# Turning activations with transposing DMA transfers in SBUF instead of TensorE transposes and bank copies

### Which function is being tuned?

```python
# x: (16, 2048, 1024); 2 sequences for each core
xn = _layernorm(x, axis=-1)
# linear attention with decay, weights out of a basis of 128
scores = jnp.einsum('btc,bsc->bts', queries, keys) * decay_weights   # keys later than the query
s = retrieved @ o_w.T * out_scale
# feed-forward with ternary weights and 8-bit activations
h = bit_linear(xn, w1)                   # 1024 -> 4096, act_quant(xn) @ weight_quant(w1).T
h = depthwise_conv1d(h, conv_w, conv_b)  # 3 taps along the sequence
h = silu(h)
g = silu(bit_linear(h, w2))              # 4096 -> 1024
x = x + s * g
```

### Which lines change?

The 32 TensorE transposes and four ScalarE copies of a group are replaced by four transposing DMA transfers from SBUF to SBUF, each of 128 tokens by 1024 features in bf16 (256 KB). ScalarE queues two of them for the normalized tokens behind step 13 of the phase before, and two for the quantized tokens in step 8. Semaphores `nT` and `qT` count 16 for each transfer and take the place of `pT` and `te`; waits that kept a bank's users apart through `te` now wait for the bank's other readers.

```diff
         def f1(p, m):
             k = 16 * p + m
             if m == 0:
-                t.wait_ge(S["te"], 4 * p + 4)
+                t.wait_ge(S["qT"], 32 * (p + 1))
...
             if tl == 0:
-                t.wait_ge(S["te"], min(4 * (i + 3) + 4, 4 * NG))
+                t.wait_ge(S["ue"], min(2 * (i + 3) + 2, 2 * NG))
+                t.wait_ge(S["su"], min(2 * (i + 3) + 2, 2 * NG))
...
-            if has_e and m == 1:
-                t.wait_ge(S["xn"], 4 * e + 2)
-                if e:
-                    t.wait_ge(S["te"], 4 * e)
+            if has_e and m == 3:
+                t.wait_ge(S["nT"], 32 * (e + 1))
                 if p == 0:
                     t.wait_ge(S["scb"], 1)
                 if p >= 3:
                     t.wait_ge(S["sx"], done + 1)
-                turn(xnb, 1, psG, 0)
-            if has_e and m == 2:
-                t.wait_ge(S["xn"], 4 * e + 4)
-                if p >= 3:
-                    t.wait_ge(S["sx"], done + 2)
-                turn(xnb, 0, psH, 1)
-            if has_e and m == 3:
-                t.wait_ge(S["te"], 4 * e + 2)
                 if e:
+                    t.wait_ge(S["ue"], 2 * e)
+                    t.wait_ge(S["su"], 2 * e)
...
-            if has_e and m == 12:
-                t.wait_ge(S["xq"], 2 * e + 1)
-                t.wait_ge(S["ue"], 2 * e + 1)
-                t.wait_ge(S["su"], 2 * e + 1)
-                turn(xqb, 1, psH, 2)
-            if has_e and m == 13:
-                t.wait_ge(S["xq"], 2 * e + 2)
-                t.wait_ge(S["ue"], 2 * e + 2)
-                t.wait_ge(S["su"], 2 * e + 2)
-                turn(xqb, 0, psG, 3)
...
         def quant_x(e, tl):
             if e:
-                v.wait_ge(S["pT"], 4 * e)
+                v.wait_ge(S["qT"], 32 * e)
...
-                    s.wait_ge(S["pT"], 4 * (e - 1) + 2)
+                    s.wait_ge(S["nT"], 32 * e)
...
-        def turned(e, k):
-
-            tl = 1 - k % 2
-            dst = xqT[e % 2] if k >= 2 else xnT
-            s.wait_ge(S["pT"], 4 * e + k + 1)
-            copy(dst[:, :, tl * 128:(tl + 1) * 128],
-                 bf(psH if k in (1, 2) else psG).rearrange("p (a q) -> p a q", a=DCK)
-                 ).then_inc(S["te"], 1)
+        def turn_n(e):
+
+            s.wait_ge(S["xn"], 4 * e + 4)
+            if e:
+                s.wait_ge(S["pXB"], e)
+            for tl in range(2):
+                s.dma_start(out=xnT[:, :, tl * 128:(tl + 1) * 128],
+                            in_=xnb[:, tl, :], transpose=True).then_inc(S["nT"], 16)
+
+        def turn_q(e):
+
+            s.wait_ge(S["xq"], 2 * e + 2)
+            if e >= 2:
+                s.wait_ge(S["pf1"], 16 * (e - 1))
+            for tl in range(2):
+                s.dma_start(out=xqT[e % 2][:, :, tl * 128:(tl + 1) * 128],
+                            in_=xqb[:, tl, :], transpose=True).then_inc(S["qT"], 16)
...
                 if has_e:
-                    if m in (1, 2):
-                        turned(e, m - 1)
...
-                    if m in (12, 13):
-                        turned(e, m - 10)
+                    if m == 8:
+                        turn_q(e)
...
                 if 0 <= p + 2 < NG and 10 <= m < 14:
                     norm(p + 2, 1 - (m - 10) // 2, (m - 10) % 2 == 1)
+                    if m == 13:
+                        turn_n(p + 2)
```

More of the change, by code:

```diff
@@ L174, in build_nc @@
              "fin", "acc",
-             "pcst", "pm", "pf1", "pcv", "pf2", "pT", "pXB", "pSB", "pAM",
+             "pcst", "pm", "pf1", "pcv", "pf2", "nT", "qT", "pXB", "pSB", "pAM",
              "pRB", "pV1", "pV0", "pU", "ps",
-             "acol", "amsk", "w1s", "ws2", "w2s", "xn", "te", "xbe", "scb", "rbe",
+             "acol", "amsk", "w1s", "ws2", "w2s", "xn", "xbe", "scb", "rbe",
              "abs", "v1e", "v0e", "ue", "sb", "sil", "gate",
@@ L307, in tensor_program @@
         t.wait_ge(S["cst"], 1)
[L309 to L316, removed]
         def f1(p, m):
@@ L415, in misc @@
                 t.wait_ge(S["ws2"], 16)
-                t.wait_ge(S["te"], 4 * e + 2)
+                t.wait_ge(S["ue"], 2 * e - 1)
+                t.wait_ge(S["su"], 2 * e - 1)
                 t.matmul(out=psH[:, 0:16], lhsT=onem[:, :], rhs=sums[:, 1, :],
@@ L421, in misc @@
                 t.wait_ge(S["amd"], i + 1)
-                if has_e:
-                    t.wait_ge(S["te"], 4 * e + 2)
-                elif p >= 3:
+                if p >= 3:
                     t.wait_ge(S["sx"], done + 2)
+                else:
+                    t.wait_ge(S["ue"], 2 * e - 1)
+                    t.wait_ge(S["su"], 2 * e - 1)
                 o = psH[:, 0:512].bitcast(F16)
@@ L479, in misc @@
                          stop=True).then_inc(S["pU"], 1)
-            if has_e and m == 12:
-                t.wait_ge(S["xq"], 2 * e + 1)
-                t.wait_ge(S["ue"], 2 * e + 1)
-                t.wait_ge(S["su"], 2 * e + 1)
-                turn(xqb, 1, psH, 2)
-            if has_e and m == 13:
-                t.wait_ge(S["xq"], 2 * e + 2)
-                t.wait_ge(S["ue"], 2 * e + 2)
-                t.wait_ge(S["su"], 2 * e + 2)
-                turn(xqb, 0, psG, 3)
             if p == -1 and m == 15:
                 t.wait_ge(S["sum1"], 16)
-                t.wait_ge(S["te"], 4)
+                t.wait_ge(S["ue"], 2)
+                t.wait_ge(S["su"], 2)
                 t.matmul(out=psG[:, 0:16], lhsT=onem[:, :], rhs=sums[:, 0, :],
```

### What did one profiled run look like?

The page is one execution under the profiler, slowest core; times in us unless marked ns, Lnnn a source line. Parts: engine busy times, 40 slices in busy tenths (PEclk is TensorE's granted clock), DMA queues, the critical chain, the costliest instruction groups (busy, mean ns, idle before and its releaser), DMA issues.

```text
span 1340.2 us, 24902 instructions; the slowest of 8 cores (1330.3 to 1340.2 us)
## 1 busy us (share of the span) xinstructions
PE 1182.4 (88%) x8666; PEld 836.1 (62%) x8666; DVE 879.0 (66%) x1294; ACT 666.3 (50%) x1097; POOL 179.0 (13%) x381
## 2 busy tenths in 40 slices
PE   0236577689999999999999999999999999999997
PEld 0124366567777777777777777777777777776543
DVE  3878868874857575666657484857575755646664
ACT  1247788744554545454545454454545454433530
POOL 0001903020202020110201020202020200000000
PEclk9997799889999999999999999999999999999999
DMA  8826723401010101010101101010101000000102
GB/s 246 272 105 222 280 90 135 185 17 64 33 64 33 56 9 64 33 64 33 64 33 41 56 33 64 33 64 33 64 17 60 22 33 32 33 32 33 64 36 75
DMA packets 23449, 97.94 MB, mean 73 GB/s; under 512 B 2848, under 2 KB 5536, under 8 KB 17952
## 3 DMA queue, kind: packets, MB, share of 16 engines
q1 hardware_dynamic: 23328, 96.35, 20.9%
HBM read 79.56 MB, written 16.78 MB: 72 GB/s over the span
## 4 chain that ended last, share of the span: by engine, by line
PE 79%; DVE 8%; issue 4%; ACT 4%; DMA 3%; POOL 1%; SPq 1%; DVEq 0%; ACTq 0%; POOLq 0%
PE psE L361 16%; PE psF L361 16%; PE psA L328 16%; PE psB L328 15%; PE psC L347 6%; PE psD L347 6%; DVE sb_raw L527 1%; DMA sb_raw<-w2r 1%; DMA sb_raw<-w1r 1%; ACT sb_raw L811 1%; PE psH L313 1%; DVE sb_sums L598 1%; PE psG L313 1%; DVE sb_bst L549 1%; DVE sb_qs L687 1%
## 5 line engine op out<-in xcount | busy, mean ns | idle before, releaser
L361 PE MATMUL psE<-sb_w2q,sb_h 128*128 128x512 fp8e4 x1024 | 388.2, 379 | 7.5 <-ACT sb_g L900 4.2
L361 PE MATMUL psF<-sb_w2q,sb_h 128*128 128x512 fp8e4 x1024 | 388.2, 379 | 0.0
L328 PE MATMUL psA<-sb_xqT,sb_w1q 128*128 128x256 bf16 x2048 | 256.2, 281 | 22.2 <-DVE sb_w1q L527 18.6
L328 PE MATMUL psB<-sb_xqT,sb_w1q 128*128 128x256 bf16 x2048 | 253.5, 279 | 21.5 <-DVE sb_w1q L527 19.0
L328 PEld LDWEIGHTS psA<-sb_xqT,sb_w1q 128*128 128x128 fp8e4 x2048 | 205.1, 101 | 76.0 <-issue 24.9
L328 PEld LDWEIGHTS psB<-sb_xqT,sb_w1q 128*128 128x128 fp8e4 x2048 | 203.9, 100 | 74.1 <-issue 23.7
L862 ACT ACTIVATE sb_h<-psD,sb_convb 128x256 f16<-128x256 f32 x256 | 107.8, 474 | 232.6 <-PE psD L347 232.6
L862 ACT ACTIVATE sb_h<-psC,sb_convb 128x256 f16<-128x256 f32 x256 | 107.7, 474 | 215.6 <-PE psC L347 215.6
L640 DVE TENSOR_TENSOR sb_h<-psB,sb_scolb 128x512 f16<-128x512 f32 x128 | 88.5, 691 | 140.7 <-PE psB L328 140.7
L687 DVE TENSOR_TENSOR sb_qs<-sb_h,sb_rb 128x1024 f32<-128x1024 f16 x128 | 156.4, 1222 | 21.3 <-ACT sb_rb L811 12.6
L361 PEld LDWEIGHTS psE<-sb_w2q,sb_h 128*128 128x128 f16 x1024 | 100.4, 98 | 110.1 <-issue 13.9
(11 more groups left out here) (130 smaller groups left out, 1106.5 us busy)
## 6 DMA issues: line engine op xcount, KB each, us to landing
sb_raw<-w2r SPq DMA_DIRECT2D x26, 1024.0 KB, 6.2
sb_xin<-x SPq DMA_DIRECT2D x16, 1024.0 KB, 4.9
sb_raw<-w1r SPq DMA_DIRECT2D x16, 1024.0 KB, 16.7
sb_xres<-x SPq DMA_DIRECT2D x32, 512.0 KB, 4.0
out<-sb_g SPq DMA_DIRECT2D x32, 512.0 KB, 2.9
sb_basis_f<-basis SPq DMA_DIRECT2D x1, 512.0 KB, 8.6
sb_basisT_f<-basisT SPq DMA_DIRECT2D x1, 512.0 KB, 8.6
sb_coef_f<-qc SPq DMA_DIRECT2D x1, 128.0 KB, 3.1
```

The lines of the kernel that those rows point to most:

```text
L328: mm = t.matmul(out=psAB[m % 2][:, cc * 256:(cc + 1) * 256], lhsT=w1q[:, 2 * m + cc, dk, :], rhs=xqT[p % 2][:, dk, :], start=(dk == 0), st ...
L361: mm = t.matmul(out=bank[:, 0:512], lhsT=ring[i % 3][:, c, 1 + tl * 128: 129 + tl * 128], rhs=w2q[:, c, o:o + 512], start=(c == 0), stop=( ...
```

### What were the times without the change?

| | |
|---|---|
| time, median of 3 runs | 1342.27 us (1341.99 to 1344.89) |
| profiled execution: its own time | 1341.77 us |
| its span on the slowest core (core 4) | 1340.2 us |
| TensorE (PE) busy in the span | 1182.4 us (88%) |
| VectorE (DVE) busy | 879.0 us (66%) |
| ScalarE (ACT) busy | 666.3 us (50%) |
| GpSimd (POOL) busy | 179.0 us (13%) |
| hardware DMA queue, share of 16 engines | 20.9% |
| chain that ended last | PE 79%, DVE 8%, issue 4%, ACT 4%, DMA 3% |

### What was predicted before the run?

The prediction took TensorE to bound the kernel from 300 to 1165 us. Removing 49 transpose blocks of 0.45 us saved 22.0 us, with nothing for earlier ones or added transfers: 1342.3 - 22.0 = 1320.3 us; predicted 1321, within 1314 to 1365 us.

### What happened to the run time?

Change in run time: +0.31%.

The change takes 1346.7 us (median, 1343.28 to 1351.02) where the kernel before took 1343.0 us beside it: a ratio of 1.0031, 95% interval 1.0019 to 1.0043. It is slower by about 4 us, where 22 us less were forecast.

The account below looks back on a forecast made before the run.

Parts of the forecast that it names:

- TensorE's clock, a rival: Part of the experiments' rival: a lower TensorE clock eats the gain, leaving 1335 us or above; no chance given.
- The claim that the transfers land in time: Saturated stretch: 64 transfers of 256 KB land before being read, about 26 us (normalized) or 35 us (quantized) after queueing.
- a slack of six steps: Normalized tokens, queued in step 13, read in step 3 of the next group: about 26 us, 16 matmuls a step.
- The way named for the other side: Saturated groups: queueing a pair holds ScalarE 7 us; 26 holds cost 70 us, about 1390 us; chance of slower 0.26.
- the prediction's price: Saturated groups: each 7 us ScalarE hold exceeds one step of slack by about 2.7 us; 26 holds cost 70 us.

### Why was the prediction wrong?

**The main cause.** The transposing transfers of the first groups run beside the loads of the weights. The second transfer of the very first pair landed after 39.8 us, where it takes 2.9 us with those loads held back, and it held VectorE for 22.9 us ahead of the sums that scale the first weights. The whole first layer started 24.8 us later (VectorE moved its first bank out at 119.5 instead of 94.7 us, median of the cores; below, this is the first eviction). That ate the gain of the steady groups. With groups 0 to 3 turned by TensorE as before and only groups 4 to 15 by transfers, the kernel took 1320.2 us, a ratio of 0.9847 (0.9831 to 0.9864) to the kernel before; with all groups by transfers the ratio is 1.0031. The difference, 1.84% or about 25 us, is what the first four groups' transfers cost, less whatever their removed transposes gave back.

TensorE's clock, a rival that no run tried by itself, does not carry the loss: from 300 to 1165 us it is granted in full (1.00, 2.4 GHz) in both kernels, and 24.8 of the 26.5 us lost by the fourth group's first eviction are lost before the first layer starts. From 150 to 300 us its mean is lower after than before (0.76 against 0.87 on the slowest cores, a mix of 1.2 and 2.4 GHz; TensorE was busy for 97 and 109 of these 150 us). Whether the remaining 1.7 us hang on that or on the transfers of groups 1 to 3 is not shown.

**The gain was sized right.** The prediction counted 49 blocks of eight transposes, 0.45 us each, in the stretch where TensorE never idles: 22.0 us, for a sum of 1320.3 us. A steady group became 1.8 us shorter (71.4 to 69.6 us), four blocks of 0.45 us; the twelve groups 4 to 15 alone gave 1.53%, 20.5 us. That the measured 1346.7 us of the whole change lies inside the predicted range of 1314 to 1365 us is luck: the only way to a longer time that the prediction named, holds of ScalarE in the saturated groups, cost nothing (see below).

**The step that failed** is the one that set the early part to zero: the 120 transposes before 300 us "lie in stretches where TensorE idles, and I give them nothing". It gave the removed transposes no gain there, which no run tried by itself, and their replacements no cost, which was wrong: that cost is the 25 us above. The claim that the transfers land in time was worked out with the DMA share of the steady stretch, 0.13, a slack of six steps, and one megabyte load that landed in 4.9 us. The first pair is issued at 37 us. The window of before from 30 to 80 us has a DMA share of 0.81 (the number before the last):

```profile
30.00:80.00 50.00, 7.79 (x50) 4.91 (x50) 40.22 (x35) 15.59 (x22) 3.87 (x20) 1.00 0.81 276
```

And beside the load of 4.9 us the page of before has the first weights' loads, of the same size, at 16.7 us (median from issue to landing):

```profile
sb_xin<-x SPq DMA_DIRECT2D x16, 1024.0 KB, 4.9
sb_raw<-w1r SPq DMA_DIRECT2D x16, 1024.0 KB, 16.7
```

There is no slack of six steps there either: the next reader of `xnT` stood ready at once. The longest wait is TensorE's, 57.5 us, and TensorE has nothing else to do then; it matters since VectorE's work is in a fixed order. VectorE computes one attention product of the first group before the remaining sums of the weights, so a late `xnT` stops the sums. Behind the sums stand the scale, the quantization and the first matmul.

**The first pair alone, and what hides behind it.** With that one pair put back on TensorE, and the other 62 transfers kept, the kernel took 1329.6 us (ratio 0.9909, 0.9895 to 0.9924): 1.22%, some 16 of the 25 us. The other third shows as soon as the first pair is gone. The first group's quantized pair, which in the change was issued after the loads had ended and landed in 2.8 us, is then issued at 57 us among the loads; it holds ScalarE for 12 us and the first eviction comes at 100.1 us, 5.4 us later than before. By the fourth group's first eviction the delay is 8.1 us (321.7 against 313.6 us); that the rest of it comes from the transfers of groups 1 to 3 is read from these times and was not tried by itself. The reverse kernel, with only the first group by transfers and the other fifteen turned by TensorE, took 1363.0 us (ratio 1.0161, 1.0146 to 1.0176), 21.6 us over before: one group of sixteen carries nearly the whole loss.

**Contention, not the transposing.** With the weights' loads held until the first pair had landed, each of its transfers took 2.9 us. The page of the change says the same without an experiment (transfers, median us from issue to landing):

```profile
sb_xnT<-sb_xnb ACTq DMA_TRANSPOSE x32, 7.1
sb_xqT<-sb_xqb ACTq DMA_TRANSPOSE x32, 2.8
```

The normalized ones take longer, for ScalarE's last normalization releases both these transfers and the next load of 1 MB, and the two meet in each steady group. In the last group, which has no such load left, the normalized ones too land in 2.8 and 2.9 us.

**The way named for the other side** was that issuing a pair holds ScalarE, and that what goes over one step of 4.3 us would cost time. (The rows named for the step show 4.57 us with a block of transposes in it; 71.4 us for 16 steps are 4.46 us.) The hold is real: 1.25 us and then 4.2 to 4.8 us for a steady normalized pair on the slowest core, as in these lines of the change's ScalarE timeline.

```profile
754.23 5.89 ACTq L888 DMA_TRANSPOSE sb_xnT<-sb_xnb  x2
760.23 0.84 ACT L839 ACTIVATE sb_h<-psD,sb_convb 128x256 f16<-128x256 f32 x2 [6.12 <-issue]
...
764.54 0.84 ACT L839 ACTIVATE sb_h<-psD,sb_convb 128x256 f16<-128x256 f32 x2 [0.44 <-PE psD L338]
```

It costs nothing there: by the prediction's price, the 1.6 us over a step, in eleven steady groups, would be some 18 us, but the SiLU that follows the hold is late and two SiLUs later ScalarE waits for TensorE again. From 312 to 1165 us TensorE is busy all the time, and the group's 1.8 us gain is whole:

```profile
312.00:1165.00 853.00, 853.00 (x6244) 607.50 (x6242) 572.51 (x913) 387.05 (x734) 115.12 (x280) 1.00 0.22 60
```

What slowed the kernel was a hold and a late landing at the start, where neither is hidden.

### What carries over to other kernels?

Price a new transfer in every stage in which it runs, the first one above all: the share of the DMA engines and the slack of the steady stretch say nothing of the transfers that are issued while the weights come in. Follow a late result through the order of the engines that wait for it; TensorE, which had nothing else to do, lost nothing by its own wait of 57 us, and VectorE, whose queue held the critical work behind its wait of 22.9 us, lost nearly all of the 24.8 us. Here the cure is to change over only where the DMA engines are free: with the first four groups left as they were, the same change was worth 1.5%.

### What did the runs show of the hardware?

A transposing transfer of 256 KB inside SBUF lands in 2.7 to 2.9 us when nothing runs beside it, and takes ScalarE 1.25 to 1.35 us to issue. Beside the loads it is slowed far more than its share of the bytes suggests: 20.8 and 39.8 us for the first pair, which moved 0.35 MB from 44 to 74 us beside 9.6 MB of loads. The queues, after (packets, MB, share of 16 engines over the span):

```profile
q1 hardware_dynamic: 23328, 96.35, 22.1%
q10 hardware_dynamic: 67584, 16.79, 7.1%
```

The 64 transfers are cut into 67,584 packets, 1056 each, most of them of 256 bytes; the loads of weights are in packets of 8 KB. Counted in the trace of the slowest core from 44 to 74 us, 1388 packets of the transfers and 1323 of the loads started: they take turns, about one for one (1.0 to 1.2 for one on the eight cores), while the loads kept 9.6 MB in this stretch (9.9 MB before). That fits a small packet waiting for a large one each time: a packet of 256 bytes took 0.018 us there, one of 8 KB 0.31 us (medians). An estimate from these numbers: if the 1056 packets of a transfer are spread evenly over the 16 engines and each waits for one load packet, a transfer takes 66 x 0.31 = 20 us and the pair 41 us. The Trainium skill ("DMA: Bandwidth & Descriptors", section "Issuing engines are not separate DMA queues") says that transfers started by different engines run on the same 16 DMA engines and interleave; the trace agrees, with these two counts.

The same section says that the time to start a DMA on the sequencer is "usually small relative to the DMA itself". Here it is not, and the measurement decides: 1.25 us of 2.8 us alone, and with loads in flight the issue of a second transfer held ScalarE for 14 to 17 us in the first pair. That the issue waits for room for its packets fits these numbers, but no run showed it.
